# A two-layer decoder on eight cores: TensorE puts the reciprocals of cross-attention 0 in rows, and the first feed-forward computes gathered tokens only

**Trace summary.** How to read it: one execution, slowest core, us unless ns; L and a number is a source line. 1 busy time by engine, 2 the same in 40 slices (tenths; PEclk the granted TensorE clock), 3 DMA queues, 4 the chain that set the end, 5 groups by cost and what they waited for, 6 DMA issues and landing times.

```text
span 243.9 us, 4392 instructions; the slowest of 8 cores (234.2 to 243.9 us)
## 1 busy us (share of the span) xinstructions
PE 216.6 (89%) x1589; PEld 173.8 (71%) x1589; DVE 155.7 (64%) x399; ACT 137.6 (56%) x319; POOL 85.1 (35%) x93
## 2 busy tenths in 40 slices
PE   7599889995899999989897997879998999979795
PEld 6468755884789988879665975767766566548794
DVE  2254688872479779757437236369999999874421
ACT  4146558761647856855459358570687646424752
POOL 1064599700000000000006206975688887800000
PEclk9999999999599999999999999999999999999999
DMA  6999731089800000101100980992000003900000
GB/s 106 294 280 237 253 126 80 0 236 242 255 0 0 32 4 0 44 0 16 20 0 3 189 190 18 210 225 102 3 0 3 0 0 110 410 3 3 0 0 9
DMA packets 5720, 22.59 MB, mean 93 GB/s; under 512 B 1514, under 2 KB 2122, under 8 KB 4420
## 3 DMA queue, kind: packets, MB, share of 16 engines
q1 hardware_dynamic: 4404, 21.37, 31.9%
q10 hardware_dynamic: 1296, 0.95, 1.9%
HBM read 17.65 MB, written 0.06 MB: 73 GB/s over the span
## 4 chain that ended last, share of the span: by engine, by line
PE 56%; DVE 23%; ACT 8%; DMA 6%; issue 5%; SPq 0%; ACTq 0%; DVEq 0%
DVE ctxT L1043 7%; PE PS L515 6%; PE PS L1124 5%; DMA inv_kept<-sums 4%; PE PS L529 4%; PE PS L1115 4%; PE PS L504 4%; DVE inv_cols L1077 4%; PE PS L530 3%; PE PS L531 3%; PE PS L506 3%; PE PS L505 3%; PE PS L269 2%; PE PS L894 2%; PE PS L870 2%
## 5 line engine op out<-in xcount | busy, mean ns | idle before, releaser
L610 ACT ACTIVATE HL<-PS 125x512 fp32r<-125x512 f32 (+1 forms) x48 | 25.7, 540 | 28.0 <-PE PS L515 22.8
L695 DVE TENSOR_TENSOR HL<-PS,HL 125x512 fp32r<-125x512 f32 (+1 forms) x48 | 29.6, 622 | 15.1 <-ACT HL L610 11.2
L679 DVE CUSTOM_DVE_ANT_0 plain<-PS,plain,consts 128x500 f32<-128x500 f32 x42 | 30.7, 735 | 9.0 <-PE PS L506 8.3
L620 ACT ACTIVATE plain<-plain,sums 128x500 f32<-128x500 f32 x42 | 29.6, 705 | 6.1 <-DVE sums L687 6.1
L788 POOL TENSOR_TENSOR HL<-plain,HL 128x500 fp32r<-128x500 f32 x3 | 3.7, 1238 | 81.8 <-ACT plain L783 81.8
L1043 DVE TENSOR_REDUCE ctxT<-PS 112x1 f32<-112x500 f32 x48 | 30.1, 671 | 0.1
L515 PEld LDWEIGHTS PS<-consts,plain 128*125 128x125 f32 x168 | 25.7, 190 | 3.3 <-ACT plain L620 0.8
L515 PE MATMUL PS<-consts,plain 128*125 128x128 f32 x168 | 26.4, 276 | 0.4 <-ACT plain L620 0.4
L529 PE MATMUL PS<-HL 125*128 125x512 f32 (+1 forms) x48 | 21.0, 437 | 4.6 <-DVE HL L695 4.6
L1017 ACT ACTIVATE plain<-PS 125x448 f32<-125x448 f32 x36 | 18.5, 544 | 9.3 <-PE PS L870 8.7
L991 POOL TENSOR_TENSOR ctxT<-ctxT,plain 125x224 f32<-125x224 f32 x30 | 22.0, 734 | 4.3
(11 more groups left out here) (189 smaller groups left out, 438.1 us busy)
## 6 DMA issues: line engine op xcount, KB each, us to landing
weights_area<-in_experts SPq DMA_DIRECT2D x8, 1024.0 KB, 8.2
HL<-HL SPq DMA_DIRECT2D x20, 187.5 KB, 3.9
ctxT<-in_ctx_T SPq DMA_DIRECT2D x2, 750.0 KB, 18.2
plain<-in_bias SPq DMA_DIRECT2D x2, 750.0 KB, 18.7
weights_area<-in_ctx_V SPq DMA_DIRECT2D x2, 750.0 KB
weights_area<-in_fold SPq DMA_DIRECT2D x1, 1024.0 KB, 8.6
vo_w<-in_vo SPq DMA_DIRECT2D x1, 1024.0 KB, 28.3
HL<-plain SPq DMA_DIRECT2D x4, 187.5 KB, 3.8
```

The costliest lines, as they stand in the source:

```text
L610: nc.scalar.activation(pH[k % 3][:, 0:width(g)], PS[0:KC, 2 + k % 3, 0:width(g)], ACT.Copy)\
L620: nc.scalar.activation(p, p, ACT.Exp, bias=neg_max[:, s:s + 1], accum_out=part_sum[:, s, j:j + 1]).then_inc(m["exp"], 1)
L679: nc.vector.tensor_tensor_reduce(prob[s][:, j * KB:(j + 1) * KB], PS[:, at % 2, 0:KB], bias_tile[s // GA][j], head_scale[:, s:s + 1], LOWE ...
L695: nc.vector.tensor_tensor(pL[k % 3][:, 0:width(g)], PS[0:KC, 2 + k % 3, 0:width(g)], pH[k % 3][:, 0:width(g)].bitcast(fp32), ALU.subtract) ...
```

**Old kernel.**

- time, median of 2 runs: 250.39 us (249.29 to 251.49)
- the profiled execution's own time: 245.74 us
- its span, slowest core (core 4): 243.9 us
- spans of cores 0 to 7: 243.0, 235.8, 240.0, 234.2, 243.9, 236.2, 235.8, 242.2 us
- mean granted TensorE clock of cores 0 to 7: 0.979, 0.993, 0.985, 1.000, 0.986, 1.000, 0.993, 0.993
- busy, PE / DVE / ACT / POOL (core 4): 216.6 / 155.7 / 137.6 / 85.1 us
- chain that ended last: PE / DVE / ACT / DMA / issue: 56 / 23 / 8 / 6 / 5 %
- chain, share of the store of the reciprocals (inv_kept<-sums): 4 %

**Task.**

```python
x = x + L0_attn(layernorm(x))           # x: 16 x 56 x 128; 16 heads of 8, rotary
x = x + L0_xattn(layernorm(x), ctx)     # 16 heads of 64, ctx: 1500 x 128, bias 56 x 1500 scaled per head
x = x + L0_ffn(layernorm(x))            # 8 experts, each takes its 14 best tokens of the 56 of a sequence
x = x + L1_attn(layernorm(x))           # circulant projections
x = x + L1_xattn(layernorm(x), ctx)     # 16 heads of 8
x = x + L1_ffn(layernorm(x))            # 8 experts on all tokens, weights from a threshold

# L0_ffn
probs = softmax(x @ gate_w)                        # B x T x 8
top_p, top_idx = top_k(transpose(probs), cap)      # cap = 2 * 56 / 8 = 14
xin = take_along_axis(x, top_idx)                  # B x 8 x 14 x 128
h = gelu(einsum('BElC,ECH->BElH', xin, w1))        # H = 512
y = einsum('BElH,EHC->BElC', h, w2) * top_p
out = zeros.at[b, top_idx].add(y)
```

**Modification.** The reciprocals no longer go through DRAM. For each of the four pairs of sequence and group, PE multiplies a column of reciprocals, broadcast as the stationary operand, with the identity into PSUM bank 7, and ACT copies the bank into `inv_cols`.

Feed-forward 0 is written anew. The picked tokens of an expert get ranks by a scan on DVE; a comparison with the slot numbers gives a matrix that picks; PE gathers 4 experts x 32 slots into 128 columns twice. The first products run in half columns (256 of 512) for four experts side by side, then come Gelu, transposes, second products, and one weighed product for each half of the experts that puts the results back to the tokens.

The second operand's rows of ones (`late_ones`) are filled on POOL during cross-attention 0, where they were filled ahead of cross-attention 1. Late keys 0 to 3 move: key 0 into the end of cross-attention 0, keys 1 to 3 around the gate.

In cross-attention 1 the products run in fours of chunks where they ran in twos; for the second sequence DVE adds three of the five last chunks, and PE sums the other two itself. The lines below leave out declarations, and feed-forward 1, whose steps stay (its functions lose the branches for layer 0).

```diff
+            def turn_inverse(b, g):
+
+                pe.wait_ge(m["inv"], 2 * b + g + 1)
+                if 2 * b + g:
+                    pe.wait_ge(m["set_inv"], 2 * b + g)
+                for j in range(SIZES[g]):
+                    c = GA * g + j
+                    mm = nc.tensor.matmul(PS[:, 7, j * 128:(j + 1) * 128], row_inv[:, c:c + 1].broadcast_to([128, 128]),
+                                          ident, start=True, stop=True)
+                mm.then_inc(m["turned_inv"], 1)
...
+                    if mine >= 0 and k == 5:
+                        turn_inverse(mine, g)
...
+            pe.wait_ge(m["set_inv"], 2 * B)
+            late_keys_tensor(pe, 0)
...
-            def keep_sums(b, g):
-
-                act.wait_ge(m["inv"], 2 * b + g + 1)
-                if b:
-                    act.wait_ge(ld_inv[g], 16 * b)
-                act.dma_start(inv_kept[g], row_inv[:, GA * g:GA * g + SIZES[g]]).then_inc(inv_out[g], 16)
-
-            def spread_sums(b, g):
-                act.wait_ge(inv_out[g], 16 * (b + 1))
+            def set_inverse(b, g):
+                act.wait_ge(m["turned_inv"], 2 * b + g + 1)
                 if b:
                     act.wait_ge(m["norm"], 2 * b + g - 1)
-                act.dma_start(inv_cols[g], inv_kept[g].rearrange("(a p) t -> a (p t)", a=1)
-                              .broadcast_to([128, width(g)])).then_inc(ld_inv[g], 16)
+                nc.scalar.activation(inv_cols[g].rearrange("p (c t) -> p t c", c=128),
+                                     PS[:, 7, 0:width(g)].rearrange("p (t c) -> p t c", c=128), ACT.Copy)\
+                    .then_inc(m["set_inv"], 1)
...
-                    if mine >= 0 and k == 4:
-                        keep_sums(mine, g)
                     if mine >= 0 and k == 7:
-                        spread_sums(mine, g)
+                        set_inverse(mine, g)
...
-            for g in (0, 2):
-                act.wait_ge(m["vp"], g + 1)
-                if g:
-                    act.wait_ge(m["vpc"], g)
-                at = (2 * g % 4) * T
-                nc.scalar.activation(vp[g // 2][:, at:at + 2 * T], PS[:, VP_BANKS[g], 0:2 * T], ACT.Copy)\
-                    .then_inc(m["vpc"], 1)
+            act.wait_ge(m["vp"], 1)
+            nc.scalar.activation(vp[0][:, 0:2 * T], PS[:, VP_BANKS[0], 0:2 * T], ACT.Copy).then_inc(m["vpc"], 1)
+            late_keys_scalar(act, 0)
...
-            for g in (1, 3):
+            for g in (1, 2, 3):
                 dve.wait_ge(m["vp"], g + 1)
                 dve.wait_ge(m["vpc"], g)
                 at = (2 * g % 4) * T
                 nc.vector.tensor_copy(vp[g // 2][:, at:at + 2 * T], PS[:, VP_BANKS[g], 0:2 * T]).then_inc(m["vpc"], 1)
+            sparse_prepare(dve, chain)
...
+        END_ADDS = 2
...
+            def sum_begin(b):
...
+            def sum_chunk(b, c):
+                pe.wait_ge(m["exp"], STEP * (4 * b + 3) + c // 2 + 1)
+                sum_up(lambda j: late_p[4 * b + j][:, c, :], False, False)
+
+            def sum_end(adds):
+                pe.wait_ge(m["added2"], adds)
+                sum_up(lambda j: late_acc2[:, j, :], False, True).then_inc(m["sum"], 1)
...
-                if 0 < c <= NC and c % 2 == 0:
-                    product(0, c - 2)
-                    product(0, c - 1)
+                if 0 < c <= NC and c % 4 == 0:
+                    for i in range(4, 0, -1):
+                        product(0, c - i)
                 if g == SUM_AT:
-                    sum_added(0)
+                    sum_begin(0)
+                    sum_end(LAST_ADDS * 4)
                 k = g - LAG - STEP * (STEPS - 1) - 1
-                if 0 <= k:
-                    product(B - 1, 2 * k)
-                    product(B - 1, 2 * k + 1)
+                for i in {1: range(0, 4), 3: range(4, 8), 4: range(8, 10)}.get(k, ()):
+                    product(B - 1, i)
+            sum_begin(B - 1)
+
+            for c in (NC - 2, NC - 1):
+                sum_chunk(B - 1, c)
+            sum_end(LAST_ADDS * 4 + END_ADDS * 4)
             product(B - 1, NC - 2)
             product(B - 1, NC - 1)
-            sum_added(B - 1)
...
+        def late_ones(pool, b):
+
+            if b:
+                nc.gpsimd.memset(late_q.bitcast(fp32)[:, :, :, QS:QCOLS], 0.0).then_inc(pool_step, 1)
+                halved[0] += 1
+                pool.wait_ge(pool_step, halved[0])
+            nc.gpsimd.memset(late_k[b][3 * QUAD:KROWS, :].bitcast(fp32), 1.0).then_inc(la["ones"], 1)
+            pool.wait_ge(la["ones"], b + 1)
+
         def late_prepare(pool):
             m = la
-            pool.wait_ge(sa[1]["zeroed"], 1)
-            nc.gpsimd.memset(late_q.bitcast(fp32)[:, :, :, QS:QCOLS], 0.0).then_inc(pool_step, 1)
-            halved[0] += 1
-            pool.wait_ge(pool_step, halved[0])
-            for b in range(B):
-                ins = nc.gpsimd.memset(late_k[b][3 * QUAD:KROWS, :].bitcast(fp32), 1.0)
-            ins.then_inc(m["ones"], 1)
-            pool.wait_ge(m["ones"], 1)
...
-            for k in range(4 * LAST_ADDS, 8 * LAST_ADDS):
-                add(k)
+            for k in range(4 * END_ADDS):
+                add(B - 1, k)
...
+        LOGIT, TURNED, RANK_TURNED, SPREAD = 1, 2, 3, 4
+        GMAX, GATES, RANK, PICKED, PUT = 1, 2, 3, 4, 5
+        SPREAD_BANK, X_BANKS, UP_BANKS, TURN_BANKS, Y_BANKS, SUM_OUT = 2, (4, 0), (1, 3, 0, 5), (4, 2, 7, 6), (1, 3), 0
...
+        def sparse_tensor(pe, n):
+            m = moe
             pe.wait_ge(xn_ready, n + 1)
-            nc.tensor.matmul(PS[0:T, GATE_BANK, 0:gate_n], XN, cols[:, gate_at:gate_at + gate_n],
+            nc.tensor.matmul(PS[0:T, GATE_BANK, 0:E], XN, cols[:, C_G0:C_G0 + E], start=True, stop=True)\
+                .then_inc(m["gate_pe"], 1)
+            warm(5, UP_BANKS[0])
+            pe.wait_ge(m["gate_dve"], GATES)
+            nc.tensor.transpose(PS[0:E, GATE_BANK, 128:128 + T], probs, ident[0:T, 0:T]).then_inc(m["gate_pe"], 1)
+            warm(6, UP_BANKS[0])
+            late_keys_tensor(pe, 3)
+            warm(3, UP_BANKS[0])
+            pe.wait_ge(m["gate_dve"], RANK)
+            nc.tensor.transpose(PS[0:T, GATE_BANK, 256:256 + E], rank_probs[:, 0:T], ident[0:E, 0:E])\
+                .then_inc(m["gate_pe"], 1)
+            for g in range(2):
+                mm = nc.tensor.matmul(PS[:, SPREAD_BANK, g * 2 * T:(g + 1) * 2 * T], spread[:, g * 128:(g + 1) * 128], rank_probs,
+                                      start=True, stop=True)
+            mm.then_inc(m["gate_pe"], 1)
+            pe.wait_ge(m["gate_dve"], PICKED)
+            for g in range(2):
+                nc.tensor.matmul(PS[:, X_BANKS[g], 0:128], xhat, picked[:, g * 128:(g + 1) * 128],
+                                 start=True, stop=True).then_inc(m["x"], 1)
+            def up(i):
+                g, c = i // 2, slice(i % 2 * 256, i % 2 * 256 + 256)
+                if i % 2 == 0:
+                    pe.wait_ge(m[("xs_dve", "xs_act")[g]], 1)
+                    for w in range(2):
+                        pe.wait_ge(ld_w[0][2 * g + w], 16)
+                for j in range(4):
+                    mm = nc.tensor.matmul(PS[32 * j:32 * j + 32, UP_BANKS[i], 0:256], moe_x[g][:, 32 * j:32 * j + 32],
+                                          expert_w1(4 * g + j)[:, c], start=True, stop=True)
+                mm.then_inc(m["up"], 1)
+            def turn(i):
+                g, h = i // 2, i % 2
+                pe.wait_ge(m["act"], i + 1)
+                if i == 1:
+                    pe.wait_ge(m["gate_dve"], PUT)
+                elif i >= 2:
+                    pe.wait_ge(la["kfull"], i + 1)
+                for f in range(2):
+                    mm = nc.tensor.transpose(PS[:, TURN_BANKS[i], f * 128:(f + 1) * 128],
+                                             moe_h[g][:, (2 * h + f) * 128:(2 * h + f + 1) * 128], ident)
+                mm.then_inc(m["tr"], 1)
+            def down(i):
+                g, h = i // 2, i % 2
+                pe.wait_ge(m["ht"], i + 1)
+                for f in (2 * h, 2 * h + 1):
+                    for j in range(4):
+                        mm = nc.tensor.matmul(PS[32 * j:32 * j + 32, Y_BANKS[g], 0:D],
+                                              moe_hT[g][:, f, 32 * j:32 * j + 32], expert_w2(4 * g + j)[:, f, :],
+                                              start=f == 0, stop=f == NF - 1)
+                if h:
+                    mm.then_inc(m["down"], 1)
+            up(0)
+            up(1)
+            turn(0)
+            up(2)
+            turn(1)
+            up(3)
+            turn(2)
+            down(0)
+            turn(3)
+            for i in range(1, 4):
+                down(i)
+            for g in range(2):
+                pe.wait_ge(m["y"], g + 1)
+                mm = nc.tensor.matmul(PS[0:T, SUM_OUT, 0:D], weigh[:, g * T:(g + 1) * T], moe_y[g],
+                                      start=g == 0, stop=g == 1)
+            mm.then_inc(m["out"], 1)
```

(141 more changed lines are left out.)

119 lines of the change are left out of this document (36 added, 83 removed).

**Predicted.** Three stretches of the slowest core were taken to carry the sum: cross-attention 0, feed-forward 0 and the end of cross-attention 1. Terms gave -17 us, -15 after allowance, 235 from 250.39; predicted 234 us, likely 226 to 242.

**Effect.** The edit saved 3.8% of the run time.

The changed kernel takes 238.87 us (median of 11 runs, 237.49 to 239.81), the kernel before 248.65 us in the same comparison (median of 10, 246.75 to 253.48). The ratio is 0.9615, 95% interval 0.9579 to 0.9652: 9.8 us less. The spread of the runs has shrunk as well. In the experiments further down, two of the seven runs of the kernel before and one of the four of the dense feed-forward are left out of the medians, because one die ran over 1% longer in them at a lower clock.

The account below looks back on a forecast made before the run.

Parts of the forecast that it names:

- allowance of 2: Whole kernel: 2 us held back from the summed gain of 17 us, since waits will reappear elsewhere.
- The store of the reciprocals: Cross-attention 0: taking out the store that ACT waits for brings slow cores down to quick ones, about -8 us.
- what replaces it: Cross-attention 0: 14 small matmuls and four 128x512 copies, with ACT and PE alternating, cost +1.5 us.
- a rival to the store: Slow cores: contention with expert weights loading, plus a slow gathered chain, gives about 251 us; within 2% had chance 0.06.
- The gathered feed-forward: Feed-forward 0: the gathered form keeps the ranking and ends near 138 instead of 145.00 us, -7 us.
- The end of cross-attention 1: Cross-attention 1: eight of sixteen DVE additions gone and products in fours, filling PE's waits for exponentials, -3 us.
- The ones filled earlier: Layer norm ahead of cross-attention 1: less disturbed because the ones are filled earlier, -0.5 us.

Follow-up runs that it names:

- the rows alone: The kernel before with only the store and read-back of the reciprocals replaced by PE's turn into rows and ACT's copy; 242.47 us, ratio 0.9817.

**Why the forecast held in direction and missed in size.**

The forecast was 234 us, a gain of 16.4 us, with a range of 226 to 242; the measured gain is 9.8 us, to 238.87. The parts of the forecast add up to 17 us, less an allowance of 2; that gives 235.4 us from 250.39, so the 234 holds about 1 us for which no part stands.

The gain has two main causes of about the same size. One is the reciprocals' way through DRAM, which is gone: with that part alone the kernel took 242.47 us against 247.34, 4.9 us less, and cross-attention 0 took 96.2 us on every core where it took 93.4 to 99.6. The other is the gathered feed-forward: with the dense one put back into the changed kernel the time rose by 4.8 us, to 243.70. What took gain back is the grouping of the late products in fours: with the first sequence's products in twos the kernel took 235.45 us, 3.4 us less. The changed kernel's time comes from another comparison than these; by the ratios to the kernel before in each comparison, the second part is 5.7 us and the third 2.3.

Step by step:

- **The store of the reciprocals, forecast at -8 us and +1.5 us for what replaces it.** The mechanism was right; the net of -6.5 us came out as 4.9 us less in time and 3.4 us on the slowest profiled core (99.6 to 96.2 us in the stage). Both terms were mis-sized. The -8 us were read from the spans of the cores, 234.2 us on core 3 to 243.9 on core 4; core 4 is 6.2 us longer than core 3 in cross-attention 0 and 3.7 in self-attention 0 (16.5 against 12.8), which the change leaves alone. The replacement costs 2.8 us (96.2 against 93.4 on core 3, whose store landed before ACT asked for it), not 1.5. PE, which is seldom idle there, spends 1.06 us on one group of four tiles, and ACT's copy of 128x512 took 1.09 us where its other copy of 125x512 took 0.60 (two of the four copies are narrower, 384 columns). So the quick cores of before became slower; the forecast let the slow ones come down to them.
- **Which cores were slow.** The order in which the store and the loads were issued goes with it. On the slow cores 0, 2, 4 and 7 of the kernel before, ACT issued the store of 2 KB after the four loads of expert weights; it landed 10.1 to 11.3 us later, and ACT waited 4.5 to 5.6 us for it. On cores 3 and 6 it came ahead of the first load and landed after 1.4 and 1.8 us. On cores 1 and 5 it came between the loads and took 7.4 and 5.4 us, with a stage of 93.5 and 95.0 us. The three later stores of each core, with these loads landed or nearly so, took 1.4 to 3.1 us. The slow cores had reached the stage later (23.8 to 24.4 us, the others 20.9 to 22.4), and the store follows 24.8 to 24.9 us after that on every core. So the expert weights, which the forecast named as a rival to the store, go with a late store and are no second cause of the slow cores: these are gone with the store although the loads stayed. Moving the loads was not tried. The first line is from core 4, whose store was issued at 49.20 us, the others are from core 3:

```profile
46.99 3.26 SPq L1252 DMA_DIRECT2D weights_area<-in_experts  x4
```

```profile
45.70 0.34 ACTq L628 DMA_DIRECT2D inv_kept<-sums  x1
46.20 2.10 SPq L1252 DMA_DIRECT2D weights_area<-in_experts  x4
...
50.47 0.33 ACTq L634 DMA_DIRECT2D inv_cols<-inv_kept  x1
```

  Behind the wait PE's granted clock fell too, on cores 0, 4 and 7; this is core 4 (the 0.58 behind the busy times is the clock). Core 2 waited 4.51 us and kept 1.00, and its stage took 96.2 us; with the fall it took 98.4 to 99.6.

```profile
60.00:66.00 6.00, 4.17 (x12) 3.51 (x13) 2.77 (x4) 4.24 (x10) 0.00 (x0) 0.58 0.97 303
```

- **The gathered feed-forward, forecast at -7 us.** Right in its mechanism, too large in size: 4.8 us by the time with the dense form put back, 3.8 to 5.1 us in the stage by core. Ranking got quicker than assumed (4.75 us after the gate's matmul on the slowest core, before 7.44), but the rest of the chain took 10.29 us there where 4.5 us had been put down. Four rounds of Gelu, transpose and copy follow each other, 0.94 us apart. On four cores a fall of the granted clock (0.72 to 0.87 in the slice from 120 us) adds 1.2 us: PE's filling matmuls, longer at that clock, stand ahead of two transposes of the gate chain and delay them by 1.2 us together, against 0.1 us on the other cores. With PE's idle time ahead of the norm filled, all cores took 14.2 us.
- **The end of cross-attention 1, forecast at -3 us.** This is the step that failed: "the products in fours" were counted as filling PE's waits. The cut in DVE's additions worked: PE's sum no longer waits for them, and with the products in twos the stage took 58.3 to 58.4 us on all cores where it took 59.5 before. But with the fours, four chunks must be ready before the first product, PE has less to do until then, and its granted clock fell to 0.64 to 0.90 in slices of 6 us on seven of eight cores. The stage took 60.1 to 61.8 us on these and 58.8 on the core whose clock stayed up. So the fours cost 0.4 us where the clock holds and up to 3.4 us where it falls. The Trainium skill, "TensorE: Matmul & The Clock Gate", Part 1, says that the gate sets the rate by how busy PE has been recently; the trace agrees on core 2, where PE was busy for 2.40 us with 10 matmuls in the 3.2 us ahead of the fall, and for 2.83 us with 26 in the same stretch with the twos, where the clock stayed at 1.00. Core 0 did the same 10 matmuls and kept 1.00, so what decides between the cores stays open.
- **The ones filled earlier, forecast at -0.5 us.** The layer norm ahead of cross-attention 1 went from 2.8 to 1.8 us, 1.0 us less. With the rows alone, where the fill is still in its old place, DVE's scaling (155.69 to 157.03 us) ends just after POOL's fill does (151.85 to 156.94); in the changed kernel POOL is idle there. These are that kernel's timeline of core 4 and then the changed kernel's of core 1:

```profile
151.85 5.09 POOL L964 MEMSET HL<- 2x6000 f32 x1
...
155.69 1.34 DVE L246 TENSOR_SCALAR xhat<-X,stats 112x128 f32<-112x128 f32 x1
```

```profile
153.78 0.34 DVE L268 TENSOR_SCALAR xhat<-X,stats 112x128 f32<-112x128 f32 x1
```

- **What the forecast didn't see: 1.0 us at the end of cross-attention 0.** DVE's preparation for the gather stands in its order ahead of the addition that the norm waits for. Its last copy, 8x256, takes 1.11 us (120.04 to 121.15), since it meets the fill of ones at its new place (115.91 to 121.01). Without the preparation the stage was 1.0 us shorter; how much of that is the fill and how much the order wasn't taken apart. The Trainium skill, "SBUF — State Buffer", section "SBUF: two separate sides", says that DVE and GpSimd share a pair of ports, which a GpSimd instruction, or a DVE instruction in a 2-port mode, holds for its whole length; the trace agrees in both places, as DVE's instruction ends 0.09 and 0.14 us after POOL's. DVE's four instructions just ahead of the copy, inside the same fill, took 0.23 to 0.29 us each and were not held.

The allowance of 2 us for waits that reappear was too small for these. The three measured parts come to -4.9 - 4.8 + 3.4 = -6.3 us. Of the other 3.5 us, 1.0 are the norm, 1.2 the cut in DVE's additions (59.5 to 58.3 us with the products in twos) and 0.4 self-attention 1, where the change also loads ACT's table after a copy instead of ahead of it and moves one product of values forward; that was not tested by itself. The rest, 0.9 us, doesn't add up between parts that were measured in two comparisons.

**What to carry to other kernels.**

Where cores with equal work differ, look at each core for a wait that only some of them have: taking it out is worth the slow core's wait less what the replacement costs all cores. Compare the cores stage by stage and not by their spans: here 3.7 of the 9.7 us between the spans stood in a stage that the change didn't touch. Grouping work to save switches also delays the first of it, and on PE the time that is left with little to do can cost its clock, which then holds every matmul of the group. Matmuls that only keep PE busy stand in the way of the next real one when the clock has fallen all the same. When work is moved into the shadow of another stage, check what stands behind it in that engine's order, and what the neighbour on POOL runs then.

**What the runs showed of the hardware.**

- A small transfer can be very late: the store of 2.0 KB was issued at 49.20 us and ACT went on at 60.45 us on core 4, while expert weights were being loaded (DMA share 0.96 from 49 to 62 us); on core 3 the same store was issued at 45.70 us, half a microsecond ahead of the loads, and ACT could go on at 50.47 without a wait.
- The granted clock fell in cross-attention 1, on core 2 at 183.2 us, although PE was busy for 5.35 us of the 6 us from 174 us and for 2.40 us of the 3.2 us ahead of the fall; its longest wait for another engine in these stretches was 0.57 us. Cores with the same program differ in it: one of eight kept 1.00.
- ACT's copy of 128x512 out of PSUM took 1.09 us when its output columns are written four apart, and 0.60 us when they lie side by side (the copy at 148.15 us in self-attention 1).
